# GroupNorm, sharpening stencil and 1x1 convolution: b to a in 64x64 tiles, more sums on TensorE, fills and weight scaling on ScalarE

**Profiler page.** The page is one execution under the profiler, slowest core; times in us unless marked ns, Lnnn a source line. Parts: engine busy times, 40 slices in busy tenths (PEclk is TensorE's granted clock), DMA queues, the critical chain, the costliest instruction groups (busy, mean ns, idle before and its releaser), DMA issues.

```text
span 1418.5 us, 15616 instructions
## 1 busy us (share of the span) xinstructions
PE 1383.2 (98%) x5932; PEld 422.3 (30%) x5932; DVE 1369.1 (97%) x791; ACT 1321.1 (93%) x1570; POOL 0.2 (0%) x4
## 2 busy tenths in 40 slices
PE   4999999999999999999999999999999999999997
PEld 1323233232322323233232322323232232332322
DVE  5899999999999999999999999999999999999995
ACT  6999999999999999999999999999999999999664
POOL 0000000000000000000000000000000000000000
PEclk8899999999999999999999999999999999999999
DMA  9777788788788788888788889788888888975334
GB/s 400 322 310 275 302 283 328 289 312 309 289 312 331 271 324 286 319 290 338 283 290 314 309 292 340 271 314 284 302 310 305 324 291 283 355 297 239 152 136 181
DMA packets 39531, 417.04 MB, mean 294 GB/s; under 512 B 4384, under 2 KB 4640, under 8 KB 6688
## 3 DMA queue, kind: packets, MB, share of 16 engines
q1 hardware_dynamic: 21024, 211.56, 43.4%
q10 hardware_dynamic: 18432, 204.48, 35.2%
HBM read 211.55 MB, written 204.47 MB: 293 GB/s over the span
## 4 chain that ended last, share of the span: by engine, by line
DVE 62%; issue 23%; PE 11%; DMA 2%; DVEq 0%; SPq 0%; ACT 0%
DVE z L434 27%; DVE q L424 25%; DVE z L441 5%; PE ps L551 2%; PE ps L561 2%; PE ps L556 2%; DMA ring<-x_dram 2%; PE ps L566 2%; PE ps L552 2%; DVE q L422 1%; DVE q L414 0%; DVE pairs L353 0%; DVE edges L372 0%; DVE z L314 0%; DVE wts L382 0%
## 5 line engine op out<-in xcount | busy, mean ns | idle before, releaser
L441 DVE SCALAR_TENSOR_TENSOR z<-ring,z 128x3104 f32<-128x3104 f32 x128 | 434.1, 3392 | 3.8
L434 DVE TENSOR_TENSOR z<-q 128x3104 f32<-128x3104 f32 x128 | 434.2, 3392 | 3.3
L424 DVE TENSOR_TENSOR q<-ring 128x3112 f32<-128x3112 f32 (+1 forms) x128 | 424.9, 3319 | 0.0
L225 ACT COPY ps<-ring 128x1536 f32<-128x1536 f32 x256 | 374.1, 1461 | 22.3 <-ACT ring L236 0.4
L236 ACT ACTIVATE ring<-ps,bias 128x1024 f32<-128x1024 f32 x256 | 284.7, 1112 | 48.6 <-PE ps L552 28.6
L561 PE MATMUL ps<-z,wts 64*128 64x512 f32 x512 | 289.6, 644 | 0.0
L562 PE MATMUL ps<-z,wts 64*128 64x512 f32 x512 | 289.6, 644 | 0.0
L551 PE MATMUL ps<-z,wts 128*128 128x512 f32 x512 | 282.0, 631 | 5.1 <-DVE z L319 3.6
L556 PE MATMUL ps<-z,wts 64*64 64x512 f32 x1024 | 277.7, 618 | 0.0
L552 PE MATMUL ps<-z,wts 128*128 128x512 f32 x512 | 262.4, 593 | 0.0
L484 PE MATMUL xsum<-ring,const 64*64 64x512 f32 x960 | 262.0, 622 | 0.0
(11 more groups left out here) (65 smaller groups left out, 585.1 us busy)
## 6 DMA issues: line engine op xcount, KB each, us to landing
ring<-x_dram SPq DMA_DIRECT2D x128, 1560.0 KB, 8.9
out_dram<-ring ACTq DMA_DIRECT2D x128, 1560.0 KB, 9.1
edges<-x_dram SPq DMA_DIRECT2D x15, 390.0 KB, 10.0
const<-consts_dram SPq DMA_DIRECT2D x1, 673.0 KB, 13.9
edges<-x_dram SPq DMA_DIRECT2D x2, 195.0 KB, 18.2
```

The costliest lines, as they stand in the source:

```text
L225: act.copy(ps[:, p % 2, :, :].rearrange("p t (r c) -> p t r c", c=W), rows).then_inc(seeded, 1)
L424: dve.tensor_tensor(q_rows(s, 1, whole)[:, :, 1:ROW], rows_of(img, r, whole)[:, :, 1:ROW], rows_of(img, r + 1, whole)[:, :, 0:ROW - 1], AL ...
L434: dve.tensor_tensor(z[:, g % 2, :, 1:ROW - 1], q_rows(s, 0, SUB)[:, :, 1:ROW - 1], q_rows(s, 1, SUB)[:, :, 2:ROW], ALU.add).then_inc(s_rea ...
L441: dve.scalar_tensor_tensor(out=zs, in0=rows_of(img, SUB * s, SUB)[:, :, 1:ROW - 1], scalar=5.0, in1=zs, op0=ALU.mult, op1=ALU.subtract).th ...
```

**Old kernel.**

| what | value |
|---|---|
| time, median of 3 | 1420.4 us |
| profiled execution: its time, its span | 1420.29 us, 1418.5 us |
| busy TensorE (PE), VectorE (DVE), ScalarE (ACT) | 1383.2, 1369.1, 1321.1 us |
| mean granted TensorE clock, share of full speed | 0.992 |
| chain of work that ended last | DVE 62%, issue 23%, PE 11% |
| VectorE q L424, z L434, z L441, mean of one | 3319, 3392, 3392 ns |
| TensorE sums of the bottom half L494 | 480 records in 60 visits, 64.3 us |
| TensorE b to a L561 and L562, mean of one record | 644 ns |
| TensorE a to b L566 and L567, mean of one record | 610 ns |
| ScalarE sums of b L214 (120 of them) | 126.4 us, 1054 ns, and 22.5 us of reads |
| data moved by DMA | 417.04 MB, mean 294 GB/s |

**Task.**

```python
x = x + conv_ref(gn(x), merge_w, merge_b)

def gn(v, G=32, eps=1e-5):
    g = v.reshape(B, G, C // G, H, W)
    m = mean(g, axis=(2, 3, 4)); s = var(g, axis=(2, 3, 4))
    return ((g - m) / sqrt(s + eps)).reshape(v.shape)

def conv_ref(x, merge_w, merge_b):
    edges = depthwise_conv(x, [[0, -1, 0], [-1, 4, -1], [0, -1, 0]])   # zero padding
    return conv1x1(x + edges, merge_w) + merge_b
```

**Patch.** There are four parts. The product of b into a, 64 rows by 128 columns twice, is cut into four of 64x64. The sums of the bottom half, four visits of one group of four matmuls after a step, become three visits of two groups within a step, and two of the six groups now sum every second tile of b, in place of ScalarE's sums of those tiles. The side borders and the row below move from VectorE to ScalarE, and so does the scaling of the weights. Semaphores are added for the new orders, the constants have 32 more columns, and a scratch area for DMA is halved.

```diff
-BOTTOM_AT = (1, 4, 8, 11)
+SUMS_AT = {2: ((1, 0, 1), (1, 2, 3)), 8: ((2, 0, 2), (2, 4, 6)), 10: ((1, 4, 5), (1, 6, 7))}
...
-                    if img > 0:
+                    if img > 0 and c % 2 == 1:
...
                         op = act.activation(unused[:, 3 * n:4 * n].rearrange("p (r c) -> p r c", c=W),
                                             rows[:, 2], ACT.Identity, accum_out=mine[:, 1])
...
+            def fill_sides(img):
+                act.wait_ge(mean_ready, img + 1)
...
+                    act.activation(pads[:, :, 0:2], pads[:, :, 0:2], ACT.Identity, bias=mean[:, 0:1])
+                    op = act.activation(pads[:, :, 2], pads[:, :, 2], ACT.Identity, bias=mean[:, 2:3])
...
+            def fill_below(img):
...
+                act.activation(row[:, 1], row[:, 1], ACT.Identity, bias=mean[:, 1:2])
+                act.activation(row[CB:P, 2], row[CB:P, 2], ACT.Identity, bias=mean[CB:P, 2:3]).then_inc(below_ready, 1)
+            def scale_weights(img):
...
+                act.wait_ge(rstd_ready, img + 1)
+                w = wts[:, img % 2, :]
+                act.activation(w[:, 0:C], const[:, 0:C], ACT.Copy, scale=rstd[:, 0:1])
+                act.activation(w[:, C:MIX], const[:, C + CB:CONST_MIX], ACT.Copy,
+                               scale=rstd[:, 1:2]).then_inc(weights_ready, 1)
...
                 if j == 13 and img + 1 < B:
                     deviation(img + 1)
+                    fill_sides(img + 1)
+                if j == 14 and img + 1 < B:
+                    scale_weights(img + 1)
+                if j == 0:
+                    fill_below(img)
...
-                fill_sides(img)
                 dve.wait_ge(neg_excess_ready, img + 1)
...
-                dve.tensor_scalar(row[:, 1], row[:, 1], mean[:, 1:2], None, ALU.add)
...
-                dve.tensor_scalar(row[CB:P, 2], row[CB:P, 2], mean[CB:P, 2:3], None, ALU.add).then_inc(pads_ready, 1)
...
-                dve.tensor_scalar(w[:, 0:C], const[:, 0:C], rstd[:, 0:1], None, ALU.mult)
-                dve.tensor_scalar(w[:, C:MIX], const[:, C + CB:CONST_MIX], rstd[:, 1:2], None,
-                                  ALU.mult).then_inc(weights_ready, 1)
...
-                    pe.matmul(top, w_ba[0:CB, :], zt[0:CB, 2], start=False, stop=h == 0, skip_group_check=True)
-                    return pe.matmul(bottom, w_ba[CB:P, :], zt[CB:P, 2], start=False, stop=h == 0,
-                                     skip_group_check=True)
+                    for cols in (slice(0, CB), slice(CB, P)):
+                        pe.matmul(top[cols], w_ba[0:CB, cols], zt[0:CB, 2], start=False, stop=h == 0,
+                                  skip_group_check=True)
+                        op = pe.matmul(bottom[cols], w_ba[CB:P, cols], zt[CB:P, 2], start=False, stop=h == 0,
+                                       skip_group_check=True)
+                    return op
...
                     b_to_a().then_inc(mixed_a, 1)
+                    if img + 1 < B:
+                        for stream_and_chunks in SUMS_AT.get(j, ()):
+                            sum_two(img + 1, *stream_and_chunks)
                     a_to_b().then_inc(mixed_b, 1)
...
-                if img + 1 < B and j in BOTTOM_AT:
-                    sum_bottom(img + 1, BOTTOM_AT.index(j))
```

More of the change, by code:

```diff
@@ L53 @@
 CONST_SEL_TOP = slice(SELECTIONS, SELECTIONS + SEL_TOP)
-CONST_BIAS = slice(SELECTIONS + SEL_TOP, SELECTIONS + SEL_TOP + 2)
-CONSTS = SELECTIONS + SEL_TOP + 2
+CONST_SEL_B = slice(SELECTIONS + SEL_TOP, SELECTIONS + SEL_TOP + SEL)
+CONST_BIAS = slice(SELECTIONS + SEL_TOP + SEL, SELECTIONS + SEL_TOP + SEL + 2)
+CONSTS = SELECTIONS + SEL_TOP + SEL + 2
 STEPS = 2 * SUBS
@@ L132, in conv_preact_kernel @@
         pads_ready = sem("pads_ready")
+        below_ready = sem("below_ready")
+        partials_cleared = sem("partials_cleared")
+        rstd_ready = sem("rstd_ready")
         q_ready = sem("q_ready")
@@ L212, in statistics @@
                                         rows[:, 2], ACT.Square, accum_out=mine[:, 2])
-                    if img > 0:
+                    if img > 0 and c % 2 == 1:
+                        if img == 1 and c == 1:
+                            act.wait_ge(partials_cleared, 1)
                         op = act.activation(unused[:, 3 * n:4 * n].rearrange("p (r c) -> p r c", c=W),
@@ L265, in deviation @@
                 act.activation(std, neg_var, ACT.Sqrt, scale=-1.0).then_inc(std_ready, 1)
+            def fill_sides(img):
+                act.wait_ge(mean_ready, img + 1)
+                first = SUB
+                while first < HALF:
+                    p0 = at(img, first)
+                    count = min(HALF - first, RING - p0)
+                    pads = ring_rows[:, p0:p0 + count, :].rearrange("p r (t c) -> p r t c",
+                                                                    c=BLOCK)[:, :, :, 0:BLOCK:W + 1]
+                    act.activation(pads[:, :, 0:2], pads[:, :, 0:2], ACT.Identity, bias=mean[:, 0:1])
+                    op = act.activation(pads[:, :, 2], pads[:, :, 2], ACT.Identity, bias=mean[:, 2:3])
+                    first += count
+                op.then_inc(pads_ready, 1)
+            def fill_below(img):
+                act.wait_ge(mean_ready, img + 1)
+                if img == 0:
+                    act.wait_ge(first_below_loaded, 16)
+                else:
+                    act.wait_ge(edges_loaded[img % 2], 16 * (img // 2 + 1))
+                row = edges[:, img % 2, ROW:].rearrange("p (t c) -> p t c", c=BLOCK)
+                act.activation(row[:, 1], row[:, 1], ACT.Identity, bias=mean[:, 1:2])
+                act.activation(row[CB:P, 2], row[CB:P, 2], ACT.Identity, bias=mean[CB:P, 2:3]).then_inc(below_ready, 1)
+            def scale_weights(img):
+                if img == 0:
+                    act.wait_ge(consts_loaded, 16)
+                act.wait_ge(rstd_ready, img + 1)
[3 more added lines that the diff above has]
+                               scale=rstd[:, 1:2]).then_inc(weights_ready, 1)
             for k in range(STEPS):
@@ L273, in _ @@
             deviation(0)
+            fill_sides(0)
+            scale_weights(0)
             for k in range(EARLY):
@@ L325, in correct_first_q @@
                 dve.tensor_tensor(left, left, mean[:, :], ALU.add).then_inc(first_q_corrected, 1)
[L327 to L343, removed]
             def means(img):
@@ L363, in scales @@
                 dve.reciprocal(rstd0, std).then_inc(step, 1)
-                row = below(img)
-                dve.tensor_scalar(row[:, 1], row[:, 1], mean[:, 1:2], None, ALU.add)
-                dve.wait_ge(step, 4 * img + 1)
+                dve.wait_ge(step, 3 * img + 1)
                 for n in range(2):
@@ L371, in scales @@
                 op.then_inc(step, 1)
-                dve.tensor_scalar(row[CB:P, 2], row[CB:P, 2], mean[CB:P, 2:3], None, ALU.add).then_inc(pads_ready, 1)
-                dve.wait_ge(step, 4 * img + 2)
+                dve.wait_ge(step, 3 * img + 2)
                 dve.tensor_scalar(newton_factor, newton, 0.5, 1.5, ALU.mult, ALU.add).then_inc(step, 1)
                 correct_first_q(img)
-                dve.wait_ge(step, 4 * img + 3)
-                dve.tensor_tensor(rstd, newton_factor, rstd0, ALU.mult).then_inc(step, 1)
-                dve.wait_ge(step, 4 * img + 4)
+                dve.wait_ge(step, 3 * img + 3)
+                dve.tensor_tensor(rstd, newton_factor, rstd0, ALU.mult).then_inc(rstd_ready, 1)
+                dve.wait_ge(rstd_ready, img + 1)
                 dve.tensor_tensor(mean_rstd, mean[:, 1:3], rstd, ALU.mult).then_inc(mean_rstd_ready, 1)
-                w = wts[:, img % 2, :]
-                dve.tensor_scalar(w[:, 0:C], const[:, 0:C], rstd[:, 0:1], None, ALU.mult)
-                dve.tensor_scalar(w[:, C:MIX], const[:, C + CB:CONST_MIX], rstd[:, 1:2], None,
-                                  ALU.mult).then_inc(weights_ready, 1)
             def total_bias(img):
@@ L420, in neighbours @@
                     whole = SUB - 1
+                    if s == SUBS - 1:
+                        dve.wait_ge(below_ready, img + 1)
                     below = edges[:, img % 2, ROW:] if s == SUBS - 1 else rows_of(img, r + SUB, 1)[:, 0]
@@ L442, in stencil @@
                                          op0=ALU.mult, op1=ALU.subtract).then_inc(z_ready if s else first_z_ready, 1)
+            dve.memset(partials[:, :, 1, :], 0.0).then_inc(partials_cleared, 1)
+            dve.wait_ge(partials_cleared, 1)
             for c in range(SUBS):
                 landed(dve, c)
-                op = dve.tensor_reduce(partials[:, 0, 1, c:c + 1], data(0, SUB * c, SUB)[:, 2], AX.XY, ALU.add)
+                if c % 2 == 1:
+                    op = dve.tensor_reduce(partials[:, 0, 1, c:c + 1], data(0, SUB * c, SUB)[:, 2], AX.XY, ALU.add)
                 if c == 1:
@@ L487, in sum_top, with sum_two @@
                     op.then_inc(xsum_ready, 1)
-            def sum_bottom(img, n):
```

(17 more changed lines are left out.)

**Outcome.** New time over old: 0.9867, so faster.

The changed kernel takes 1401.45 us (median of 4 runs, 1401.26 to 1401.98), against 1420.45 us for the kernel before on the same chip. The ratio is 0.9867 with a 95% interval of 0.985 to 0.9884: 19.0 us, or 1.3%, less.

The account below looks back on a forecast made before the run. VectorE was taken to set the pace, with TensorE close behind; 1.3 us an image returned, 21 us in all, gives 1420.4 - 21 = 1399 us, 8 times in 10 between 1392 and 1411, with 0.84 for faster by over 0.2%.

Parts of the forecast that it names:

- The term for VectorE: Side borders, row below and weight scaling leave VectorE: 30.0 us of recorded busy time, of which 1.3 us an image returns.
- TensorE stays behind VectorE: TensorE's added sums, about 2 us an image, fit in its 2.6 us of waits, so VectorE still sets the pace.
- 2 us an image of new sums: On TensorE, 30 more groups of sums cost about 32 us, from 60 visits that took 64.3 us.
- 2.6 us of waits: TensorE's waits for VectorE per image, from 23.5 us for z and 18.5 us for the sums.
- the faster b to a: On TensorE, b to a in its neighbours' tiling drops two tiling changes per eight-row tile, saving up to 0.2 us a step.
- strongest way to a slower kernel: Four 64x64 products cost TensorE 0.2 us more a step, 3.2 an image; time about 1460 us; chance of slower 0.10.
- 4.2 us an image less of sums: ScalarE loses four sums of b an image, about 4.2 us.
- some 2.3 us: Estimated work ScalarE takes on per image for fills and scaling, with fills done several us before VectorE reads them.
- one image's stretch: Taken as 88.6 us for one image, with VectorE busy 87.95 and ScalarE 85.81.

**Why the prediction was right, and where its terms were off.**

**The main cause.** VectorE sets the pace, and it lost about 1.25 us an image of small work that stood between its long passes. With that work alone put back on VectorE the kernel took 1420.42 us, a ratio of 1.0001 (0.9991 to 1.0011) to the kernel before: without that part nothing of the 19.0 us is left. The forecast was 1399 us from 21 us of such savings; measured were 1401.45 us.

**The term for VectorE.** The prediction took 30.0 us of recorded time of the moved operations and counted on 1.3 us an image of the 1.87, since small operations overlap in the records and some hid waits. The timelines show 1.25 us (1.10 to 0.71 and 1.92 to 1.06). Eleven of the 14 periods between images' means are 84.27 to 84.35 us, against 85.61 on average before: 1.3 us. Three were longer (84.70, 84.84, 84.85), which cost about 1.4 us in all: in two of them VectorE waited 0.47 and 0.49 us for TensorE, in the third 0.30 us for nothing that the profile shows. The average is then 1.19 us an image over those 14, and the stretches at the start and the end gave 0.5 and 1.7 us.

**"TensorE stays behind VectorE": right, but not for the reason that was given.** The prediction set 2 us an image of new sums against 2.6 us of waits, and treated the faster b to a as something on top. Both sizes were off, and it is the faster b to a that carried the step. The 2.6 us were waits of weight loads (42.0 us in all), and a weight load can wait while the matmuls ahead of it still stream. The matmuls themselves waited only 2.7 and 1.4 us for the same two results, and TensorE was busy for nearly the whole of an image. From the list of waits of the kernel before (releaser, us in total, times, longest us), and one of its images (window, length, busy us and count of TensorE, its weight loads, VectorE, ScalarE and GpSimd, then granted clock, DMA share, GB/s):

```profile
PE small L514 <- DVE sums L299: 2.7, 12, 0.3
...
PE ps L551 <- DVE z L441: 1.4, 7, 0.3
```

```profile
292.62:378.15 85.53, 85.00 (x374) 25.92 (x373) 84.88 (x51) 82.66 (x100) 0.00 (x0) 1.00 0.85 304
```

With b to a put back to two products, and everything else as changed, the kernel took 1424.46 us, slower than before; TensorE was busy through the image's whole 85.87 us, and 91% of the chain was its own. By the starts of the matmuls in the timelines, a visit of two groups of sums puts the next a to b back by 1.87 us, and a visit of one group put the work behind it back by 1.15 to 1.20 us. Three of the former in place of four of the latter make the new sums cost about 0.9 us an image, not 2. So TensorE's work before was by estimate about 85.0 of 85.6 us, room for 0.6 us and not 2.6. It was also longer than the 84.3 us that VectorE now needs for an image, which the prediction did not take off the room: with TensorE as it was, by the same estimate, only about 0.6 of VectorE's 1.3 us could have come back. The faster b to a was needed, and is worth 23 us in the changed kernel (1424.46 to 1401.45).

**The faster b to a.** The prediction put it at up to 0.2 us a step, from two changes of tiling fewer in a tile of eight rows. Measured were 2.10 to 1.89 us a step for b to b and b to a. The Trainium skill, page "TensorEngine Tiling (Array Packing)", section "Tiling Modes", says that a change of tiling mode drains the engine, while a mere change of tile within a mode does not. The trace agrees: passes start 0.43 to 0.49 us apart within the 64x64 shape, and 0.53 us from the last of them to the first of another shape.

**The prediction's strongest way to a slower kernel** was that four small products would keep TensorE 0.2 us longer a step. They kept it 0.2 us less.

**ScalarE.** The prediction set 4.2 us an image less of sums against "some 2.3 us" of fills and scaling. The fills and scaling took 3.1 us (50.2 us in 16 images). The sums were worth more too, as the 4.2 us left out the read of each sum's result: sums and reads fell from 126.4 + 22.5 to 63.2 + 11.2 us, 4.7 us an image. So ScalarE gained 24.3 us of busy time, 1.5 us an image, near the 1.9 that was forecast, because two errors partly cancelled. No time hung on the difference here; but with the sums put back alone the kernel took 1429.13 us and 68% of the chain was ScalarE's. The Trainium skill, page "ScalarE: Activation LUTs", section "What ACT_TABLE_LOAD costs", has about 280 ns + 0.833 ns an element for an activation with a bias from memory. For 130 elements that is an estimate of 388 ns, and the trace shows 400 and 398.

**A number that was misread.** The prediction called 88.6 us one image's stretch. That is the span divided by 16; an image takes 85.6 us, and start and end have the rest. The sum did not use it.

In short: the work taken off VectorE makes the gain, and the tiles and the sums on TensorE together make none without it (1420.42 us). But without the tiles TensorE takes the pace (1424.46 us), and with the old sums ScalarE does (1429.13 us), and the kernel ends slower than before. What the work taken off VectorE brings with neither of them was not tried.

**What to carry to other kernels.**

Where the busy times of three engines are within 5% of each other, price a change by the engine that sets the pace, and then ask of each other engine how much its own work may grow before it takes over; here TensorE's was about half a microsecond an image. Room is read from the idle time of the matmuls themselves, or from a run that fills it, not from the waits of weight loads, which overlap with matmuls that still stream. Group TensorE's work by tile shape: cutting a product into the shape of its neighbour saved a tenth of the time of both with no less arithmetic.

**What the runs showed of the hardware that was not expected.**

After four of the changes of image TensorE's granted clock fell for some 3 us; in the kernel before no such stretch was seen. The windows of the kernel after around one of them (window, length, busy us and count of TensorE, its weight loads, VectorE, ScalarE and GpSimd, then granted clock, DMA share, GB/s):

```profile
707.50:709.00 1.50, 1.32 (x12) 1.32 (x12) 1.50 (x5) 1.50 (x2) 0.00 (x0) 1.00 1.04 441
709.00:712.40 3.40, 3.40 (x7) 1.38 (x7) 3.12 (x6) 1.82 (x3) 0.00 (x0) 0.55 0.45 191
```

And VectorE in its timeline, just behind:

```profile
712.66 3.39 DVE L457 TENSOR_TENSOR z<-q 128x3104 f32<-128x3104 f32 x1 [0.47 <-PE ps L581]
```

In the second window the granted share was 0.55, near the lower of the two levels (1.2 of 2.4 GHz). What the engine did ahead of it: it waited 0.58 us for VectorE's sums, and then ran the six short products of the group averages, in twelve records, for 1.4 us. The two passes of one product of a into a then took 1.92 us in place of 1.03. Twice such a stretch reached VectorE, with 0.47 and 0.49 us of waiting for a z buffer; those are the periods of 84.84 and 84.85 us. The mean granted clock is 0.987 after and 0.992 before. An engine that is given more room can so lose a little of it again, where its pause meets a stretch of small matmuls. That the pause has to do with the fall is argued from the order of events; no run isolated it. The other traces fit it in part. With VectorE's work put back such a fall came after four changes of image, and with the sums put back after one, there behind a wait of 1.08 us for the weights. There was none where the waits ahead of the short products stayed at or under 0.27 us (the kernel before) or did not occur (b to a in two products). But the kernel after has twelve such waits, of 0.44 to 0.64 us, and only four falls, so the wait alone does not decide it.
